# Cutting the shared expert's 704 features into five chunks of 128 and one mixed chunk

## The chip, the cores and the metric

The kernel runs on one core of a Trainium2 chip. The metric is the device time in microseconds (us) of one execution; three executions of the kernel before took 764.89, 766.68 and 769.17 us, with a median of 766.68 us. The core has five engines, each with its own instruction queue: PE (TensorE, matrix products; PEld is its loading of weights), DVE (VectorE), ACT (ScalarE), POOL (GpSimd) and SP (SyncE, which issues most DMAs). They wait for each other through semaphores.

## What is computed

One transformer layer on 2 x 1024 tokens of width 256: an attention branch and a feed-forward branch, both fed by the same normalised input, and added to it. The change lies in the shared expert of the feed-forward branch, a gated MLP with 704 hidden features that every token goes through:

```python
def ffn(inp):                                   # (2, 1024, 256)
    x = w_norm * inp * rsqrt(mean(inp * inp) + 1e-6)
    ...                                         # router: top 4 of 32 experts, 128 slots for each expert
    y = einsum('ecf,efh->ech', silu(g) * u, w_down)         # 32 experts of 176 features
    ...                                         # each token gathers its 4 rows of y, times their weights
    sh = silu(x @ sw_gate) * (x @ sw_up) @ sw_down          # sw_gate, sw_up: 256 x 704; sw_down: 704 x 256
    sh = sigmoid(x @ w_shared_gate) * sh
    return inp + out + sh
out = x + attention(xn) + ffn(xn)
```

All of it is in float32 but for the attention scores, which take split bfloat16 parts.

## The kernel before

The program has two parts. `attend` normalises, projects, routes the tokens and runs the attention in 8 groups of 4 heads (`pe_group`, L351); `feed_forward` (L920) does the rest. Between them all engines meet.

**The shared expert's layout.** The 704 features are cut into six chunks `f`, five of 118 and one of 114 (`FCH`, L40), the most even cut that fits 128 partitions. The 2048 tokens are cut into four blocks `b` of 512. For one chunk of one block, `gate_up_piece` (L200) multiplies 118 columns of weights by 512 tokens, twice for the gate (the 256 input features stand in two halves, `c`) and twice for the up part: four matmuls, which leave 118 x 512 gate values in one PSUM bank and as many up values in the bank beside it. A float32 matmul stands in the trace as two instructions, so a chunk is eight. ACT then takes the gate's silu (L1178), DVE multiplies it by the up part into `shid` (L1248), and later `shared_tail` (L1041) contracts the six chunks with `sw_dn` (L1057, six matmuls for each 128 tokens).

**When it runs.** Chunks 0 and 1 of block 0 are slipped into the last attention group as 16 half matmuls of 256 tokens (L379 to L386). Chunks 2 to 5 of block 0 open `feed_forward` on PE, with the transposition of the first expert's tokens (`tokens_T`) between chunks 4 and 5. Then come the 32 experts (`gate_up`, `hidden_T`, `down`), whose rows and weights SP loads two experts at a time into two buffers; the load of the next two waits for the `gate_up` of the two before (L1113). Then PE runs block 1's six chunks, the tail of block 0, block 2's chunks, the tail of block 1, block 3's chunks, and the tails of blocks 2 and 3 (L1219 to L1226). From the chunk of index 4 on, `shared_gate_up` waits until DVE has emptied the banks of the chunk two before it (L1035).

**Around it.** After each tail DVE runs `mix` (L1269): for each of the block's four tiles of 128 tokens it adds the shared expert's and the attention's part and then the four expert rows (L1287) that POOL's indirect DMAs gather (L1144). There are three buffers for gathered rows, so POOL gathers tile t when DVE is done with tile t-3. DVE's products of the next block stand behind the whole `mix` in its queue (L1297 to L1299). At the start of the experts, DVE inverts the softmax sums, SP writes them back (L1106), and POOL and DVE scale the attention's output beside the experts; DVE waits for POOL's copy before the third expert's product (L1261).

**The shared weights' loads.** SP issues them during the first attention group (L501 to L504): one DMA for the gate, one for the up part, six for the rows of `sw_down`. In its queue the next attention group's bias DMAs (`bias`, L339) stand behind them.

## Time and profile before

| What | us |
|---|---|
| median of three executions (764.89 to 769.17) | 766.68 |
| span of the profiled execution, first to last instruction | 761.7 |
| PE busy in the span | 675.9 (89%) |
| DVE, ACT, POOL busy | 459.1, 371.1, 240.6 |
| chunks 2 to 5 of block 0 and the first two experts, 506.00 to 523.88 | 17.88, PE busy 17.07 |
| experts, 523.88 to 612.94 | 89.06, PE busy 80.77, DMA share 0.88 |
| block 1's chunks and the first half of block 0's tail, 612.94 to 642.20 | 29.26, PE busy 29.26 |
| from there to the same point of block 1's tail, 642.20 to 679.02 | 36.82, PE busy 36.39 |
| and of block 2's, 679.02 to 715.89 | 36.87, PE busy 36.40 |
| the rest, 715.89 to 761.7 | 45.81, PE busy 22.41 |

The page gives the profiled execution's span and no time of its own; the 5.0 us between its span and the median of the runs lie before its first and behind its last instruction. Stages are cut at times that the profile's views show. A busy engine is not always the bound: the chain of work that ended last, which the profile follows back from the last instruction, tells which work the end waited for.

### The profile page before, as it was taken

To read this page: it belongs to the slowest core of one execution; us is meant where nothing else is said; L and a number is where in the kernel's file an instruction comes from. 1 tells how busy PE (TensorE), PEld (TensorE's weight loads), DVE (VectorE), ACT (ScalarE), POOL (GpSimd) and SP (SyncE) were. 2 spreads that over 40 slices of the span, in tenths; PEclk is the share of its full clock that TensorE was granted. 3 is DMA by queue.
4 is the path that set the end of the run, shared out by engine and by line. 5 is a ranking of instruction groups with operands and counts; after the bars stand their busy time and mean duration, and the time that the engine had idled before them with its cause. 6 is when DMAs were issued, how large, how long until landed. Compare 5 with 4: busy or idle time off the path is not lost. (4 is left out here: it accounts for less than half of the span.)

```text
span 761.7 us, 10672 instructions
## 1 busy us (share of the span) xinstructions
PE 675.9 (89%) x3148; PEld 296.9 (39%) x3148; DVE 459.1 (60%) x659; ACT 371.1 (49%) x767; POOL 240.6 (32%) x237
## 2 busy tenths in 40 slices
PE   2676875999999999899999999999889999999970
PEld 1333541223323223223223223335666646474750
DVE  6834789788888888768888883013323323434433
ACT  2471341577777777667777777862233320101000
POOL 7238123987777000000000000002223161717171
PEclk9898896799999999999999999999999999999995
DMA  8389423843706024051140600037999821306297
GB/s 261 143 219 217 113 75 79 143 144 102 206 16 107 7 48 66 3 91 23 34 80 1 112 1 2 1 64 191 279 262 286 252 87 35 117 25 114 32 93 83
DMA packets 77925, 80.22 MB, mean 105 GB/s; under 512 B 12217, under 2 KB 71508, under 8 KB 76146
## 3 DMA queue, kind: packets, MB, share of 16 engines
q1 hardware_dynamic: 70642, 66.70, 35.4%
q0 software_dynamic: 6144, 12.61, 9.3%
q8 instruction: 28, 0.46, 0.2%
q10 hardware_dynamic: 1088, 0.26, 0.2%
q14 instruction: 23, 0.19, 0.1%
HBM read 53.97 MB, written 29.36 MB: 109 GB/s over the span
## 5 line engine op out<-in xcount | busy, mean ns | idle before, releaser
L312 DVE TENSOR_REDUCE mx<-psum 128x1 f32<-128x1024 f32 x263 | 309.9, 1218 | 72.7 <-PE psum L297 71.8
L408 ACT ACTIVATE prob<-psum 128x512 f32<-128x512 f32 x512 | 265.3, 603 | 87.2 <-PE psum L373 84.9
L297 PE MATMUL psum<-k_mem,q_mem 96*128 96x512 bf16 x526 | 200.4, 396 | 23.2 <-DVE mx L312 14.6
L373 PE MATMUL psum<-q_mem,k_mem 98*128 98x512 bf16 x512 | 192.9, 386 | 2.9 <-issue 2.8
L397 PE MATMUL psum<-prob,v_stack 128*32 128x512 f32 x1024 | 138.5, 610 | 0.7 <-ACT prob L408 0.7
L373 PEld LDWEIGHTS psum<-q_mem,k_mem 98*128 98x128 bf16 x512 | 48.9, 98 | 160.7 <-ACT prob L408 115.7
L1135 POOL COPY k_mem<-wide 128x1024 f32<-128x1024 f32 x8 | 8.3, 1035 | 274.7 <-DMA wide<-k_mem 274.7
L202 PE MATMUL psum<-xfT,sw_gu 128*118 128x512 f32 (+2 forms) x208 | 86.6, 561 | 3.1 <-DVE mx L312 1.2
L1144 POOL DMA_INDIRECT q_mem<-slot_y,slot x64 | 64.9, 1014 | 70.3 <-DVE res L1287 49.0
L297 PEld LDWEIGHTS psum<-k_mem,q_mem 96*128 96x128 bf16 x526 | 51.4, 101 | 81.2 <-DVE mx L312 27.1
L1248 DVE TENSOR_TENSOR prob<-k_mem,psum 118x512 f32<-118x512 f32 (+1 forms) x24 | 16.4, 687 | 94.5 <-ACT k_mem L1178 94.5
L632 POOL DMA_INDIRECT slot_x<-xf,slot x64 | 62.4, 975 | 20.2 <-issue 19.2
L1178 ACT ACTIVATE k_mem<-psum 118x512 f32<-118x512 f32 (+1 forms) x24 | 14.2, 597 | 86.8 <-PE psum L202 86.7
L202 PEld LDWEIGHTS psum<-xfT,sw_gu 128*118 128x118 f32 (+1 forms) x208 | 37.3, 181 | 48.7 <-issue 43.7
L1287 DVE SCALAR_TENSOR_TENSOR res<-q_mem,wsel,res 128x256 f32<-128x256 f32 x64 | 30.8, 485 | 26.1 <-DMA q_mem<-slot_y,slot 24.2
L1263 DVE TENSOR_TENSOR k_mem<-k_mem,psum 128x176 f32<-128x176 f32 x32 | 10.8, 338 | 57.4 <-ACT k_mem L1164 57.4
L1009 PE MATMUL psum<-q_mem,k_mem 128*128 128x352 f32 x128 | 43.5, 461 | 0.7 <-ACT k_mem L1152 0.7
L1057 PE MATMUL psum<-sw_dn,prob 118*128 118x256 f32 x192 | 42.8, 379 | 0.0
L397 PEld LDWEIGHTS psum<-prob,v_stack 128*32 128x32 f32 x1024 | 20.4, 108 | 54.5 <-ACT prob L408 43.7
L1057 PEld LDWEIGHTS psum<-sw_dn,prob 118*128 118x128 f32 x192 | 36.4, 190 | 6.8 <-issue 1.9
L1137 POOL TENSOR_TENSOR wide<-wide,k_mem 128x1024 f32<-128x1024 f32 x8 | 18.8, 2349 | 60.5 <-DVE k_mem L1265 60.5
L1158 ACT COPY k_mem<-psum 128x256 f32<-128x256 f32 x32 | 11.9, 373 | 45.2 <-DMA slot_y<-k_mem 35.1
(155 smaller groups left out, 544.0 us busy)
## 6 DMA issues: line engine op xcount, KB each, us to landing
k_mem<-k_parts SPq DMA_DIRECT2D x54, 128.0 KB, 7.3
q_mem<-in_L_ffn_w_gate_dram SPq DMA_DIRECT2D x16, 352.0 KB, 4.1
q_mem<-in_L_ffn_w_up_dram SPq DMA_DIRECT2D x16, 352.0 KB, 4.9
q_mem<-in_L_ffn_w_down_dram SPq DMA_DIRECT2D x16, 352.0 KB
v_stack<-v_wide SPq DMA_DIRECT2D x9, 512.0 KB, 9.6
slot_x<-prob SPq DMA_DIRECT2D x8, 512.0 KB
v_wide<-v_stack SPq DMA_DIRECT2D x16, 256.0 KB, 3.5
q_mem<-slot_x SPq DMA_DIRECT2D x16, 256.0 KB, 3.6
```

The source lines that it names most:

```text
L202: return pe.matmul(psum[0:FCH[f], shared_bank(b, f) + s, lo:lo + n], sw_gu[:, c, s, FOFF[f]:FOFF[f] + FCH[f]], xfT[:, c, N * b + lo:N * b ...
L297: ins = pe.matmul(psum[:, bank + kh, :], q_stack[0:SROWS, mod % 3, j, P * qt:P * (qt + 1)], k_stack[0:SROWS, mod % 3, j, N * kh:N * (kh + ...
L312: dve.tensor_reduce(mx[:, w:w + 1], pair, AX.X, ALU.max).then_inc(mbank_free, 1)
L373: pe.matmul(psum[:, 4 + (off + u) % SBANKS, :], k_stack[0:KROWS, buf, j, P * kt:P * (kt + 1)], q_stack[0:KROWS, buf, j, N * qh:N * (qh + 1 ...
L397: last = pe.matmul(psum[32 * j:32 * (j + 1), 4 + SBANKS, :], v_stack[:, buf, kt, j, :], prob[:, (off * STEPS + s) % 3, j, :], start=(kt == ...
L408: act.activation(prob[:, (off * STEPS + s) % 3, j, :], psum[:, 4 + (off + u) % SBANKS, :], ACT.Exp, scale=SCALE).then_inc(exp_done, 1)
L632: pool.indirect_dma_start(out=slot_x, out_offset=bass.IndirectOffsetOnAxis(ap=slot[:, k, t:t + 1], axis=0), in_=xf[:, t, :], in_offset=Non ...
L1009: last = pe.matmul(psum[:, 2 + r % 2, 0:2 * FF], xbT[r % 2][:, c, :], wgu[:, r, c, :, :].rearrange("p s f -> p (s f)"), start=(c == 0), st ...
L1057: last = pe.matmul(psum[:, 6 + i, HID * t:HID * (t + 1)], shid[0:FCH[f], NF * (b % 2) + f, P * tt:P * (tt + 1)], sw_dn[0:FCH[f], f, :], st ...
L1137: pool.tensor_tensor(attT[:, g, :], attT[:, g, :], den[1], ALU.mult).then_inc(norm_ok, 1)
L1144: pool.indirect_dma_start(out=rows[t % 3][:, k, :], out_offset=None, in_=v["slot_y"], in_offset=bass.IndirectOffsetOnAxis(ap=slot[:, k, t: ...
L1287: ins = dve.scalar_tensor_tensor(res[:, tile, :], rows[tile % 3][:, k, :], wsel[:, k, tile:tile + 1], res[:, tile, :], ALU.mult, ALU.add)
```

## The change

The features are now cut into five chunks of 128 and a sixth that holds the last 64 gate features and the last 64 up features side by side. In `sw_gu` the order of a row's 1408 columns becomes: 640 gate columns of full chunks, 64 gate columns, 64 up columns, 640 up columns, so that columns 640 to 767 are the mixed chunk's weights. Its two matmuls give the gate on PSUM partitions 0 to 63 and the up part on 64 to 127 of the same bank; ACT writes the silu from partitions 0 to 63 to partitions 64 to 127 of its buffer, and DVE multiplies on partitions 64 to 127. The contraction takes all 128 partitions of every chunk; for the mixed one, rows 0 to 63 of `sw_dn` are set to zero once, by a memset on POOL at the start of the program. The up weights are loaded by two DMAs (one of 64 columns, so in runs of 256 bytes), the rows of `sw_down` by two instead of six.

```diff
--- before.py
+++ after.py
@@ -37,8 +37,9 @@
 EXPERTS, TOPK, FF, CAP = 32, 4, 176, 128
 SLOTS = EXPERTS * CAP
 FS = 704
-FCH = [118] * 5 + [114]
-FOFF = [118 * i for i in range(6)]
+NFULL = FS // P
+FREST = FS - NFULL * P
+NF = NFULL + 1
 FHALF = FF // 2
 BLK = TOK // N
 TPB = N // P
@@ -93,8 +94,8 @@
         k_stack = k_mem[:, :].bitcast(BF16).rearrange("p (b j t) -> p b j t", b=3, j=GH)
         v_stack = sb("v_stack", [P, 3, KT, GH, 32])
         prob = sb("prob", [P, 3, GH, N])
-        sw_gu = sb("sw_gu", [P, HC, 2, FS])
-        sw_dn = sb("sw_dn", [FCH[0], len(FCH), HID])
+        sw_gu = sb("sw_gu", [P, HC, 2 * FS])
+        sw_dn = sb("sw_dn", [P, NF, HID])
         ident = sb("ident", [P, P])
         before = sb("before", [P, P], BF16)
         ones_b = sb("ones_b", [P, P], BF16)
@@ -199,7 +200,9 @@
 
 def gate_up_piece(pe, psum, sw_gu, xfT, b, f, s, c, lo=0, n=N):
 
-    return pe.matmul(psum[0:FCH[f], shared_bank(b, f) + s, lo:lo + n], sw_gu[:, c, s, FOFF[f]:FOFF[f] + FCH[f]],
+    at = s * (FS + FREST) + P * f if f < NFULL else P * NFULL
+    w = sw_gu[:, c, at:at + P]
+    return pe.matmul(psum[:, shared_bank(b, f) + s, lo:lo + n], w,
                      xfT[:, c, N * b + lo:N * b + lo + n], start=(c == 0), stop=(c == HC - 1))
 
 
@@ -264,7 +267,7 @@
     scattered = sem("scattered")
 
     mats = [(v["pq"], v["aq"]), (v["pk"], v["ak"]), (v["pv"], v["av"]), (v["po"], v["ao"])]
-    CONSTS = 11
+    CONSTS = 12
 
     plan = schedule()
     jobs = [e for e in plan if e[0] in JOBS]
@@ -378,7 +381,7 @@
                     av_step(pe, G, off, s - 1, peel)
                 if j == 0 and peel == "last":
                     if s == 0:
-                        pe.wait_ge(late_in, 16 * (2 + len(FCH)))
+                        pe.wait_ge(late_in, 16 * 5)
                         pe.wait_ge(mbank_free, UNITS * GROUPS + EARLY)
                     f, part, part_of_n, c = s // 8, s // 4 % 2, s // 2 % 2, s % 2
                     ins = gate_up_piece(pe, psum, v["sw_gu"], xfT, 0, f, part, c, N // 2 * part_of_n, N // 2)
@@ -498,10 +501,13 @@
             load_v(sp, 1, 1)
             load_v(sp, 2, 2)
             sgu = v["sw_gu"]
-            sp.dma_start(sgu[:, :, 0, :], v["sw_gate"].rearrange("(c p) f -> p c f", p=P)).then_inc(late_in, 16)
-            sp.dma_start(sgu[:, :, 1, :], v["sw_up"].rearrange("(c p) f -> p c f", p=P)).then_inc(late_in, 16)
-            for i, (o, n) in enumerate(zip(FOFF, FCH)):
-                sp.dma_start(v["sw_dn"][0:n, i, :], v["sw_down"][o:o + n, :]).then_inc(late_in, 16)
+            up_src = v["sw_up"].rearrange("(c p) f -> p c f", p=P)
+            sp.dma_start(sgu[:, :, 0:FS], v["sw_gate"].rearrange("(c p) f -> p c f", p=P)).then_inc(late_in, 16)
+            sp.dma_start(sgu[:, :, FS:FS + FREST], up_src[:, :, P * NFULL:FS]).then_inc(late_in, 16)
+            sp.dma_start(sgu[:, :, FS + FREST:2 * FS], up_src[:, :, 0:P * NFULL]).then_inc(late_in, 16)
+            sp.dma_start(v["sw_dn"][:, 0:NFULL, :],
+                         v["sw_down"][0:NFULL * P, :].rearrange("(f p) h -> p f h", p=P)).then_inc(late_in, 16)
+            sp.dma_start(v["sw_dn"][P - FREST:P, NFULL, :], v["sw_down"][NFULL * P:FS, :]).then_inc(late_in, 16)
             for h in range(2):
                 bias(sp, 1, 1, h)
             with sp.Fori(0, (GROUPS - 2) // 3) as it:
@@ -513,7 +519,7 @@
                     load_v(sp, (G + 2) % GROUPS, (off + 2) % 3)
                     for h in range(2):
                         bias(sp, G + 1, (off + 1) % 3, h)
-            sp.wait_ge(late_in, 16 * 8)
+            sp.wait_ge(late_in, 16 * 5)
             sp.wait_ge(zero_out, 16 * 9)
 
             sp.wait_ge(stack_in[GROUPS % 3], 16 * STACK_DMAS * (GROUPS // 3 + 1))
@@ -548,6 +554,7 @@
                       allow_small_or_imprecise_dtypes=True).then_inc(const_ok, 1)
             for i in range(2):
                 pool.memset(v_stage[:, i, :, :, HD:32], 1.0).then_inc(const_ok, 1)
+            pool.memset(v["sw_dn"][0:P - FREST, NFULL, :], 0.0).then_inc(const_ok, 1)
             pool.wait_ge(const_ok, CONSTS)
             for buf in range(2):
                 pool.memset(k_stack[SROWS:KROWS, buf, :, :], 1.0).then_inc(ones_ok, 1)
@@ -974,10 +981,9 @@
     ysb = [take(HID) for _ in range(2)]
     den = [take(SEQ) for _ in range(2)]
     rc = take(GROUPS * SEQ // 32)
-    ssilu = [take(N)[0:FCH[0], :] for _ in range(2)]
+    ssilu = [take(N) for _ in range(2)]
     ET = EXPERTS // 4
-    NF = len(FCH)
-    shid = v["prob"][0:FCH[0], :, :, :].rearrange("p a b n -> p (a b) n")
+    shid = v["prob"][:, :, :, :].rearrange("p a b n -> p (a b) n")
 
     rows = [qm[:, 1024 * i:1024 * (i + 1)].rearrange("p (k h) -> p k h", k=TOPK) for i in range(3)]
     ro = den[0][:, 0:N]
@@ -1033,7 +1039,7 @@
         i = NF * b + f
         if i >= 4:
             pe.wait_ge(shid_ok, i - 1)
-        for s in range(2):
+        for s in range(2 if f < NFULL else 1):
             for c in range(HC):
                 last = gate_up_piece(pe, psum, sw_gu, xfT, b, f, s, c)
         last.then_inc(sgu_ps, 1)
@@ -1055,7 +1061,7 @@
                 tt = 2 * i + t
                 for f in range(NF):
                     last = pe.matmul(psum[:, 6 + i, HID * t:HID * (t + 1)],
-                                     shid[0:FCH[f], NF * (b % 2) + f, P * tt:P * (tt + 1)], sw_dn[0:FCH[f], f, :],
+                                     shid[:, NF * (b % 2) + f, P * tt:P * (tt + 1)], sw_dn[:, f, :],
                                      start=(f == 0), stop=(f == NF - 1))
             last.then_inc(sh_ps, 1)
             if n:
@@ -1175,7 +1181,9 @@
                     act.wait_ge(sgu_ps, i + 1)
                     if i >= 2:
                         act.wait_ge(shid_ok, i - 1)
-                    act.activation(ssilu[i % 2][0:FCH[f], :], psum[0:FCH[f], shared_bank(b, f), :], ACT.Silu).then_inc(ssilu_ok, 1)
+                    to, of = (ssilu[i % 2], psum[:, shared_bank(b, f), :]) if f < NFULL else (
+                        ssilu[i % 2][P - FREST:P, :], psum[0:FREST, shared_bank(b, f), :])
+                    act.activation(to, of, ACT.Silu).then_inc(ssilu_ok, 1)
 
             def out_resonance(b):
                 act.wait_ge(ro_ps, b + 1)
@@ -1238,15 +1246,15 @@
             def shared_hidden(b):
                 for f in range(NF):
                     i = NF * b + f
-                    n = FCH[f]
+                    lo, up = (0, shared_bank(b, f) + 1) if f < NFULL else (P - FREST, shared_bank(b, f))
                     if i == 3:
                         dve.wait_ge(sums_in, 16 * GH)
                         dve.reciprocal(rc, rc).then_inc(recip_ok, 1)
                     dve.wait_ge(ssilu_ok, i + 1)
                     if b >= 2:
                         dve.wait_ge(sh_ps, 2 * (b - 1))
-                    dve.tensor_tensor(shid[0:n, NF * (b % 2) + f, :], ssilu[i % 2][0:n, :],
-                                      psum[0:n, shared_bank(b, f) + 1, :], ALU.mult).then_inc(shid_ok, 1)
+                    dve.tensor_tensor(shid[lo:P, NF * (b % 2) + f, :], ssilu[i % 2][lo:P, :],
+                                      psum[lo:P, up, :], ALU.mult).then_inc(shid_ok, 1)
 
             def hidden_out(e, r, drained):
                 dve.wait_ge(hidT_ps, e + 1)
```

Two places in the queues show it. On PE, at the start of `feed_forward` (L202 and L205 are the shared expert's matmuls, L1001 and L1007 the transposition of an expert's tokens, L1009 and L1015 an expert's gate and up), before:

```order
L202 MATMUL psum<-xfT,sw_gu 118x512 x12
L1001 MATMUL psum<-ident,q_mem 128x128 x2
L202 MATMUL psum<-xfT,sw_gu 114x512 x4
L1009 MATMUL psum<-q_mem,k_mem 128x352 x2
L1001 MATMUL psum<-ident,q_mem 128x128 x2
L1009 MATMUL psum<-q_mem,k_mem 128x352 x2
```

Four matmuls, the gate and the up part of 114 features, stand between the first expert's transposition and its gate and up. Now:

```order
L205 MATMUL psum<-xfT,sw_gu 128x512 x12
L1007 MATMUL psum<-ident,q_mem 128x128 x2
L205 MATMUL psum<-xfT,sw_gu 128x512 x2
L1015 MATMUL psum<-q_mem,k_mem 128x352 x2
L1007 MATMUL psum<-ident,q_mem 128x128 x2
L1015 MATMUL psum<-q_mem,k_mem 128x352 x2
```

The last chunk of block 0 has two matmuls instead of four, and what follows stands as before. On SP, at the loads of the shared weights (the rows of `q_mem<-nmT` are the next group's bias), before:

```order
L336 DMA v_stack<-v_wide 128x8x128 x2
L501 DMA sw_gu<-in_L_ffn_sw_gate_dram 128x2x704
L502 DMA sw_gu<-in_L_ffn_sw_up_dram 128x2x704
L504 DMA sw_dn<-in_L_ffn_sw_down_dram 118x256 x5
L504 DMA sw_dn<-in_L_ffn_sw_down_dram 114x256
L343 DMA q_mem<-nmT 2x16x32 x8
```

Eight DMAs stand between the attention's own loads and the bias. Now:

```order
L339 DMA v_stack<-v_wide 128x8x128 x2
L505 DMA sw_gu<-in_L_ffn_sw_gate_dram 128x2x704
L506 DMA sw_gu<-in_L_ffn_sw_up_dram 128x2x64
L507 DMA sw_gu<-in_L_ffn_sw_up_dram 128x2x640
L508 DMA sw_dn<-in_L_ffn_sw_down_dram 128x5x256
L510 DMA sw_dn<-in_L_ffn_sw_down_dram 64x256
L346 DMA q_mem<-nmT 2x16x32 x8
```

Five DMAs instead of eight stand ahead of the bias.

## Rows read from the trace of the kernel before

**Rows 1.** The page: its first line, the chain that ended last by line, one DMA group.

```profile
span 761.7 us, 10672 instructions
...
PE psum L202 8%; DMA q_mem<-in_L_ffn_w_up_dram 5%; DMA q_mem<-slot_y,slot 3%; PE psum L1057 3%; PE psum L1009 3%; PE psum L1028 2%; DVE res L1287 2%; PE psum L1046 1%; POOL q_mem L1144 1%; PE psum L1001 1%; DMA q_mem<-in_L_ffn_w_down_dram 1%; SPq L1085 0%; SPq L1082 0%; PE psum L1018 0%; DVE res L1275 0%
...
v_wide<-v_stack SPq DMA_DIRECT2D x16, 256.0 KB, 3.5
```

**Rows 2.** That chain in order of time, the shared expert's places: start us, us, what.

```profile
517.10 3.43 PE psum L202 x8
...
524.81 4.26 DMA q_mem<-in_L_ffn_w_up_dram
...
612.94 20.60 PE psum L202 x48
633.54 3.43 PE psum L1046 x8
...
656.37 13.99 PE psum L202 x32
```

**Rows 3.** Groups by shape (count, busy us, mean ns, idle before, releaser).

```profile
L202 PE MATMUL psum<-xfT,sw_gu 128*118 128x512 f32 x144 | 63.0, 594 | 1.9 <-PEq L437 1.0 <-DVE prob L1248 0.9
...
L202 PEld LDWEIGHTS psum<-xfT,sw_gu 128*118 128x118 f32 x176 | 31.7, 182 | 41.2 <-issue 36.1 <-DVE prob L1248 2.6
...
L1057 PEld LDWEIGHTS psum<-sw_dn,prob 118*128 118x128 f32 x160 | 30.3, 189 | 6.0 <-issue 1.9
```

**Rows 4.** Timeline where the experts begin: start us, us, engine, instruction [idle before].

```profile
520.57 0.60 ACT L1178 ACTIVATE k_mem<-psum 114x512 f32<-114x512 f32 x1 [2.79 <-PE psum L202]
...
521.75 0.32 ACT L1164 ACTIVATE k_mem<-psum 128x176 f32<-128x176 f32 x1 [0.59 <-PE psum L1009]
...
524.32 1.04 POOL L1135 COPY k_mem<-wide 128x1024 f32<-128x1024 f32 x1 [274.72 <-DMA wide<-k_mem]
...
526.43 0.34 DVE L1263 TENSOR_TENSOR k_mem<-k_mem,psum 128x176 f32<-128x176 f32 x1 [1.53 <-ACT k_mem L1164]
...
527.89 0.40 DVE L1255 COPY k_mem<-psum 88x256 f32<-88x256 f32 x1
...
529.61 1.03 PE L1028 MATMUL psum<-q_mem,k_mem 88*128 88x256 f32 x4
```

**Rows 5.** That place, a window: us, busy by engine, PEclk, DMA share, GB/s.

```profile
522.00:524.00 2.00, 1.60 (x7) 1.13 (x8) 0.34 (x1) 0.46 (x3) 0.00 (x0) 1.00 0.08 14
```

**Rows 6.** Timeline of DVE and POOL in the shared blocks.

```profile
634.21 0.69 DVE L1248 TENSOR_TENSOR prob<-k_mem,psum 114x512 f32<-114x512 f32 x1 [2.75 <-ACT k_mem L1178]
...
683.52 1.00 POOL L1144 DMA_INDIRECT q_mem<-slot_y,slot  x1 [16.10 <-DVE res L1287]
...
720.38 1.00 POOL L1144 DMA_INDIRECT q_mem<-slot_y,slot  x1 [16.14 <-DVE res L1287]
```

**Rows 7.** Timeline of PE and PEld in the second and in the last attention group.

```profile
183.78 0.38 PE L373 MATMUL psum<-q_mem,k_mem 98*128 98x512 bf16 x1
...
489.07 0.40 PEld L202 LDWEIGHTS psum<-xfT,sw_gu 128*118 128x118 f32 x2
...
489.29 0.60 PE L202 MATMUL psum<-xfT,sw_gu 128*118 128x256 f32 x2
```

**Rows 8.** Timeline of SP's queue at the shared weights' loads.

```profile
150.60 0.51 SPq L502 DMA_DIRECT2D sw_gu<-in_L_ffn_sw_up_dram  x1
151.15 13.90 SPq L504 DMA_DIRECT2D sw_dn<-in_L_ffn_sw_down_dram  x6
165.10 13.12 SPq L343 DMA_DIRECT2D q_mem<-nmT  x8
```

**Rows 9.** What SP's queue waited for from 150 to 190 us: total, times, longest.

```profile
SPq L343 <- DVE nmT L324: 7.4, 1, 7.4
```

**Rows 10.** Timeline of POOL at the start of the program.

```profile
2.88 0.31 POOL L544 MEMSET wq<- 64x256 f32 x1
...
14.52 2.38 POOL L561 TENSOR_TENSOR res<-res,wide 128x1024 f32<-128x1024 f32 x1 [1.80 <-DVE wide L841]
```

## The prediction

> **What bounds the kernel now.** I read the chain of waits first, then its pieces in order of time. The profiled span is 761.7 us, and the shared expert's gate and up matmuls (L202) are the costliest line of the chain, 8% of the span [rows 1]. The chain shows where they stand on it: 8 instructions in 3.43 us just before the first expert, 48 in 20.60 us for block 1, 32 in 13.99 us for block 2 (and the same again at 693.24 for block 3) [rows 2]. The first two are back to back: 20.60 / 48 = 3.43 / 8 = 0.429 us each. So in each of the four blocks PE sets the pace through the last chunks, and what those matmuls lose the chain loses, unless something that stood just behind takes over. What does not depend on PE there are the experts' loads and POOL's gathers; the timelines of both places are the next thing to read [rows 4 to 6].
>
> The times reported are longer than the span: the median of the runs is 766.68, so 766.68 - 761.7 = 5.0 us lie outside it. The change touches none of that, so I take the difference off the span and put the 5.0 back. The three runs differ by 4.3 us among themselves, about 0.3% to either side of the median; less than 0.5% (3.8 us) is about what a measurement can't tell from no change.
>
> **Matmuls removed.** A chunk is four matmuls, eight instructions. The mixed chunk has two matmuls, four instructions, of the same 512 columns. It is the last chunk of each block, so it never falls into the half matmuls of the attention. Four blocks lose 4 x 4 = 16 instructions of 0.429 us: 1.72 us a block, 6.86 us in all. The other matmuls keep their count and the columns that move through, only more outputs (128 for 118) and more summed rows (128 for 118); the back-to-back rate of L1046, which has 128 of both, is 3.43 / 8 = 0.429 us too [rows 2].
>
> **Weight loads get 10 columns wider.** 118 columns load in 182 ns, 128 (L1057) in 189 [rows 3]: +7 ns. In the chunks a load lies beneath a matmul of 429 ns, so it costs nothing. The tightest place is the last attention group, where a half matmul's first load starts at 489.07 and its matmul at 489.29 [rows 7]: 220 ns for what will be 189. Nothing, then; if all 32 loads there stuck out by 7 ns, 0.2 us.
>
> The row says that loads run beneath matmuls: 48 instructions take 20.60 us with nothing left for the loads. The Trainium skill, "TensorE: Matmul & The Clock Gate", section "Part 3: Packing small matmuls — row/col tiling", says that a weight load overlaps a running matmul only when it goes to other rows of the array. Here both use the same rows, so by that rule the loads would stand in the open; the trace does not agree, and I go by the trace. What the rule would make of the time is a rival below.
>
> **The mixed chunk's silu and product.** The gate and up part now have half the partitions and the same 512 elements each. No row shows ACT writing to other partitions than it reads. The nearest are the old chunk's, 0.60 us [rows 4] and 0.69 [rows 6], and I take these; half of them is the lower bound, twice the upper. In blocks 1 to 3, L1046's 3.43 us cover both: DVE's product starts at 634.21, ends at 634.90, and the first matmul that wants it comes after L1046, at 636.97 [rows 2, 6], 2.07 us later. Twice both durations would add 1.3 us, still covered. In block 0 the silu ends at 521.17 and ACT's next work on the chain starts at 521.75 [rows 4]: 0.58 us of room against 0.60 at the upper bound. So 0, at worst 0.02 us.
>
> **Where the experts begin, block 0's 1.72 us.** PE reaches the first expert earlier, and with it the second expert's gate and up, which release the next load, the one that lands 4.26 us after 524.81 [rows 2]. The DMA engines are nearly idle just before (share 0.08 from 522 to 524 [rows 5]), so the load can move into that gap. What does not move is POOL's copy, which waits for written-back softmax sums: 524.32 to 525.36 [rows 4]. DVE waits for it before the third expert's product, now at 526.43; that would like to start at 524.71 and can't before 525.36, so it is 0.65 us late. Behind it in DVE's queue stands the copy at 527.89 [rows 4], which comes 0.65 us late too: at 526.82 in place of 526.17, ending by 527.22. PE wants it at 529.61 - 1.72 = 527.89 [rows 4]. So 0.67 us remain, and the whole 1.72 us should pass on to the end of the experts. The least is 0.
>
> **Blocks 1 to 3, 1.72 us each.** Behind each tail DVE mixes and the gathers follow. POOL has waited 16.10 and 16.14 us before the first gather of such a stretch [rows 6], for DVE; that gather is released by DVE's work, which comes 1.72 us earlier with PE. Its buffer order is unchanged. In the last stretch, from 720.38 on, gathers set the pace alone; they start after block 3's chunks, so all four savings come before them. I take all three at 1.72; the least is 0 where the gathers' own queue is still draining.
>
> **Loads of the shared weights.** The 64-column piece has 256 runs of 256 bytes; no row shows such a load. The nearest is v_wide's, 256 KB in runs of 512 bytes, landing after 3.5 us [rows 1]. The six loads of `sw_down` kept SP for 13.90 us and the up part for 0.51 [rows 8]; four DMAs now take their place. At 0.51 each they take 2 us, at 13.90 / 6 = 2.3 each 9.3: less than the 14.4 now, either way. Behind them stand only the next group's bias DMAs, four of which wait 7.4 us for DVE in any case [rows 9] and end at 178.22 [rows 8], while the group's first scores start at 183.78 [rows 7]. So SP's gain of some 5 to 12 us ends in that wait: 0.
>
> **Memset.** One more on POOL, 0.31 us like those of 64 x 256 beside it, ahead of work that then waits 1.80 us for DVE [rows 10]: 0. Waits on the load semaphore change their number only.
>
> **Sum.** 4 x 1.72 = 6.9 us: a span of 754.8 and a time of **759.8 us**.
>
> **Rivals.**
> *The experts keep block 0's part.* The stage is crowded with transfers, and DVE's late copy leaves only 0.67 us. If the loads or that copy hold PE back, the experts end at the old time: 3 x 1.72 = 5.2 us, so 761.5. For it: the wait for POOL is fixed in time. Against: the empty gap from 522 to 524.
> *The gathers take over.* If the gathers of later tiles still drain when the next stretch wants them, blocks 2 and 3 give nothing: 3.4 us, so 763.2. For it: the final stretch is paced by gathers. Against: POOL's 16 us of waiting in each stretch.
> *No gain.* Some work beside PE that the chain hides is as late as PE in every block: 766.7. Against it: the 0.429 us rate, which leaves PE no gap.
> *Slower.* The small runs make the shared weights' loads so slow that the second group's bias is late, and each microsecond more stalls the attention. It decides from the point where the loads run over the 7.4 us wait and the 5.6 us behind it (183.78 - 178.22), less a landing of some 2 to 4 us: about 10 us longer than now. To be 0.5% slower than before it must also eat the 6.9 gained and 3.8 more: 21 us longer, so 35 in place of 14.4, and a time over 770.5. Against it: the piece is 64 KB, a quarter of what v_wide's DMA lands in 3.5 us. The Trainium skill, "DMA: Bandwidth & Descriptors", section "Specifications", wants at least 512 bytes in a transfer for full rate and so speaks against this split; no run yet shows its price here.
> *Weight loads in the open.* A mechanism in which each chunk matmul waits for its load: 16 x (0.429 + 0.182) = 9.8 us saved, and 192 remaining loads longer by 7 ns, 1.3 us lost; 8.4 less, so 758.2. Against it: the 20.60 us for 48. The rule of the Trainium skill named above would come out so.
>
> **How the numbers follow.** Forecast 0.68; experts keep block 0's part 0.15; gathers 0.08; no gain 0.03; slower 0.04; loads in the open 0.02. The range runs from the forecast less the runs' spread of 2.3 us, 757.5, to just over the gathers' case, 763.5; outside it lie the cases of no gain and slower, 0.07, and some disturbance of the measurement. Faster by over 0.5% means below 762.85: the forecast, the experts' case and the open loads, 0.85, less 0.03 for the spread, as 761.5 is only 1.3 us under the line. Same: gathers, no gain and that 0.03, 0.14. Slower: 0.04.
>
> **What would show it.** In the changed kernel's profile the chunk matmuls should be 192 instructions, not 208, at the same 0.429 us. The chain's pieces should read 4 for 8 before the first expert, 44 for 48 in 18.9 us, 28 for 32 in 12.3. The stretches between DVE's mixes should shrink from 36.8 to about 35.1 us and the experts' stage keep its length. The loads' issue should end well before 165 us. I am wrong in the first place if the experts' stage is longer by up to 1.7 us, in the second if a stretch keeps its 36.8 us with a longer wait for a gather, in the third if the second attention group's first scores wait for the bias.

## The result and the profile after

The changed kernel takes 761.5 us (median of 16 runs) against 766.75 for the kernel before (16 runs beside them): a ratio of 0.9929, 95% interval 0.9905 to 0.9954, so 5.4 us less, between 3.5 and 7.3. The forecast was 759.8, range 757.5 to 763.5, faster: the time lies in the range, 1.7 us over the forecast. Two repeats of the same kernel, below, gave 0.9862 and 0.9869. The ratios leave out runs over 1.5% above the fastest of the same kernel; the medians keep them.

The profile of the first execution is a puzzle at first sight: its span is no shorter than the one before [rows 1]. The page's first line and the chain by line:

```profile
span 762.6 us, 10637 instructions
...
PE psum L205 8%; DMA q_mem<-in_L_ffn_w_up_dram 5%; PE psum L1063 3%; PE psum L1015 3%; DMA q_mem<-slot_y,slot 2%; PE psum L1034 2%; POOL q_mem L1150 2%; DVE res L1295 1%; PE psum L1052 1%; PE psum L1007 1%; DMA q_mem<-in_L_ffn_w_down_dram 1%; SPq L1091 0%; SPq L1088 0%; PE psum L1024 0%; DVE res L1283 0%
```

The program's lines have moved: the chunk matmuls are L205 (L202 before), attention's output projection L1052 (L1046), `sw_down` L1063 (L1057), DVE's sums of gathered rows L1295 (L1287). The chain in order of time, at the shared expert's places (start us, us, what), is the counterpart of [rows 2]:

```profile
510.02 12.23 PE psum L205 x24
...
522.48 1.72 PE psum L205 x4
...
618.53 18.88 PE psum L205 x44
637.41 3.43 PE psum L1052 x8
...
660.22 12.28 PE psum L205 x28
...
695.56 12.28 PE psum L205 x28
```

4 for 8, 44 for 48, 28 for 32 and again: every piece of the chain has lost its four instructions at 0.429 us (18.88 / 44). The first line is the other side: 24 instructions that took 10.53 us in before (506.35 to 516.88) now take 12.23, and 1.70 us are gone again.

To see where the rest of a span goes I cut each profile at the same events, in us: up to the first attention scores ("start"); the attention, up to the second part's first chunk matmul; from there to SP's third load of an expert's tokens (`q_mem<-slot_x`, the first that waits for PE to be done with a buffer), "block 0", which holds the row of 24 matmuls shown beside it; the experts, up to block 1's first chunk matmul; block 1 up to DVE's first mix; the two stretches between mixes; the rest. Without the 24 the columns add up to the span.

| execution | start | attention | (the 24) | block 0 | experts | block 1 | mix to mix | mix to mix | rest | span |
|---|---|---|---|---|---|---|---|---|---|---|
| before | 135.82 | 370.53 | 10.53 | 17.53 | 88.89 | 29.43 | 36.82 | 36.87 | 45.81 | 761.7 |
| before, again | 135.05 | 370.18 | 10.53 | 17.52 | 92.52 | 29.43 | 36.88 | 36.92 | 46.80 | 765.3 |
| before, third | 134.77 | 369.15 | 10.53 | 17.53 | 89.73 | 29.43 | 36.78 | 36.92 | 46.99 | 761.3 |
| after | 137.81 | 372.21 | 12.23 | 17.52 | 90.83 | 27.70 | 35.09 | 35.34 | 46.10 | 762.6 |
| after, again | 137.04 | 372.20 | 12.23 | 17.52 | 91.49 | 27.70 | 35.08 | 35.16 | 46.11 | 762.3 |
| after, third | 136.29 | 369.88 | 10.54 | 15.83 | 90.40 | 27.70 | 35.07 | 35.21 | 45.92 | 756.3 |

Three kinds of column stand apart. Block 1 and the two stretches are nearly the same in every execution of a kernel, and there the change is worth 1.73, 1.69 to 1.81 and 1.53 to 1.76 us: the 1.72 forecast. Start, attention and experts differ between executions of one kernel by 1 to 4 us, and the profile of "after" caught a late start (2.0 us more than before) and a long attention (1.7) beside 1.9 more in the experts. Block 0 has two values, and they go with the 24 matmuls. The windows of that place tell why (us, busy by engine, PEclk, DMA share, GB/s). Before:

```profile
506.00:508.00 2.00, 1.65 (x4) 0.83 (x5) 0.00 (x0) 1.72 (x3) 0.00 (x0) 1.00 0.12 8
```

The first profile after:

```profile
510.00:512.00 2.00, 1.98 (x3) 0.97 (x4) 0.09 (x1) 1.99 (x3) 0.00 (x0) 0.52 0.22 20
512.00:514.00 2.00, 2.00 (x5) 0.76 (x4) 1.19 (x2) 0.36 (x1) 0.00 (x0) 0.63 0.73 36
514.00:516.00 2.00, 2.00 (x6) 0.89 (x5) 0.00 (x0) 0.57 (x1) 0.00 (x0) 1.00 0.83 158
```

The third profile after:

```profile
506.00:508.00 2.00, 1.83 (x5) 0.90 (x6) 0.00 (x0) 1.86 (x3) 0.00 (x0) 1.00 0.19 18
```

In the first profile after, the granted clock falls to about half (the 1.2 GHz level) as the second part begins and is back at 514 us; 24 matmuls lose 1.70 us, just what block 0 had gained. In the third it stays at 1.00 and block 0 is 1.70 shorter. So the execution that the profile shows is one of the poorer ones (764.36 us, the second longest of the 16), and the 16 runs are what counts.

### The profile page after: what moved, and what is told of

Its sections match the earlier page's. It is cut to its first block and busy times, and to the rows that moved or that the text cites. A ratio compares the mean times of both kernels' runs of the same rounds, so it can differ in the third digit from the quotient of the medians.

```text
span 762.6 us, 10637 instructions
## 1 busy us (share of the span) xinstructions
PE 673.5 (88%) x3131; PEld 297.8 (39%) x3132; DVE 459.6 (60%) x659; ACT 371.1 (49%) x767; POOL 241.5 (32%) x238
## 5 line engine op out<-in xcount | busy, mean ns | idle before, releaser
L205 PE MATMUL psum<-xfT,sw_gu 128*128 128x512 f32 (+1 forms) x192 | 81.4, 568 | 3.2 <-DVE mx L315 1.2
L1256 DVE TENSOR_TENSOR prob<-k_mem,psum 128x512 f32<-128x512 f32 (+1 forms) x24 | 16.4, 687 | 90.2 <-ACT k_mem L1186 90.1
L205 PEld LDWEIGHTS psum<-xfT,sw_gu 128*128 128x128 f32 x192 | 36.8, 194 | 44.5 <-issue 39.5
L1186 ACT ACTIVATE k_mem<-psum 128x512 f32<-128x512 f32 (+1 forms) x24 | 14.2, 595 | 81.8 <-PE psum L205 81.8
L1295 DVE SCALAR_TENSOR_TENSOR res<-q_mem,wsel,res 128x256 f32<-128x256 f32 x64 | 30.8, 485 | 26.6 <-DMA q_mem<-slot_y,slot 24.7
L1015 PE MATMUL psum<-q_mem,k_mem 128*128 128x352 f32 x128 | 43.5, 461 | 0.7 <-ACT k_mem L1158 0.7
L1063 PE MATMUL psum<-sw_dn,prob 128*128 128x256 f32 x192 | 42.7, 379 | 0.0
L1063 PEld LDWEIGHTS psum<-sw_dn,prob 128*128 128x128 f32 x192 | 36.6, 190 | 6.6 <-issue 1.9
```

Of the source, the lines that this page charges most:

```text
L205: return pe.matmul(psum[:, shared_bank(b, f) + s, lo:lo + n], w, xfT[:, c, N * b + lo:N * b + lo + n], start=(c == 0), stop=(c == HC - 1))
L1015: last = pe.matmul(psum[:, 2 + r % 2, 0:2 * FF], xbT[r % 2][:, c, :], wgu[:, r, c, :, :].rearrange("p s f -> p (s f)"), start=(c == 0), st ...
L1063: last = pe.matmul(psum[:, 6 + i, HID * t:HID * (t + 1)], shid[:, NF * (b % 2) + f, P * tt:P * (tt + 1)], sw_dn[:, f, :], start=(f == 0), ...
L1295: ins = dve.scalar_tensor_tensor(res[:, tile, :], rows[tile % 3][:, k, :], wsel[:, k, tile:tile + 1], res[:, tile, :], ALU.mult, ALU.add)
```

## The experiments

### The same two kernels again

No edit: the changed kernel twice more, the one before twice more.

> The changed kernel once more. Theory A (every block passes its 1.72 us on; the 12.23 us for 24 instructions at 510.02 in the first profile of it is a chance fall of the granted clock): ratio to the kernel before 0.991, and a profile in which the first 24 chunk matmuls take 10.3 to 10.6 us again, unless the clock falls in it too. Theory B (block 0's part is always lost where the experts begin): ratio 0.993, and the first 24 take 12.2 us, or the experts' stage is again 91 and not 89 us long.

> The kernel before, for a second profile of it. Theory A: its granted clock may also fall to half at the start of the second part, since it stands idle there as long as the changed one; its experts' stage (89.06 us in the first profile) varies by 1 to 2 us from one execution to the next. Theory B: 24 instructions in 10.5 us and the experts in 89.1 us, as in the first.

> The kernel before, a third profile. If the fall of the clock at the start of the second part is chance in both kernels, 24 instructions take 10.5 or 12.2 us, and the experts' stage lies between 88 and 92.5 us as in all profiles so far; if it belongs to the changed kernel alone, 10.5.

> The changed kernel, a third profile. Chance: 24 instructions in 10.5 or 12.2 us, the first attention group's scores from 135.3 to 137.8 us, the experts 88 to 92.5 us, the stretches between mixes 35.1 us. If the fall belongs to the changed kernel: 12.2 us for the third time.

Measured against the runs of before beside them: after 757.06 us, 0.9862 (0.9824 to 0.9901), and 756.02 us, 0.9869 (0.9799 to 0.994, two runs); before 767.24 us, 0.9996 (0.9954 to 1.0039), and 764.81 us, 0.9997 (0.9961 to 1.0034). The three ratios of the changed kernel, weighed by their runs, give (16 x 0.9929 + 6 x 0.9862 + 2 x 0.9869) / 24 = 0.9907, 7.1 us; the forecast was 6.86. The first measurement's 5.4 alone is thus no sign of a missing term. But the first two intervals, 0.9905 to 0.9954 and 0.9824 to 0.9901, do not overlap: the measurements scatter by more than their intervals say, so that 7.1 lies so near to 6.86 is in part luck, and the argument rests on the stretches.

The first repeat met neither theory as it was put: its ratio is below both, and its profile shows the signs named for theory B, 12.23 us for the 24 and 91.49 us for the experts. The third profile, with 10.54 us, shows that the 12.23 is not always there.

### Does block 0's part pass through the experts?

The mixed chunk's matmuls of block 0 alone are run five times, 16 instructions more than the changed kernel.

```diff
-        for s in range(2 if f < NFULL else 1):
+        for s in range(2) if f < NFULL else [0] * (5 if b == 0 else 1):
```

> The changed kernel, with the mixed chunk's two matmuls of block 0 done five times over (the same result): 4 x 4 instructions of 0.429 us = 6.87 us more on PE just before the first expert, nothing else changed. Theory A: all of it reaches the end, some 768.4 us, ratio to the kernel before 1.002, and the experts' stage keeps its length of 89 to 91 us. Theory B (what PE does there is hidden by the experts' loads and by POOL's copy): the stage gets shorter by part of the 6.9 us, and the time stays at 761.5 to 765, ratio 0.993 to 0.998.

Measured: 768.3 us, 1.0019 (0.9977 to 1.006). The chain of waits (start us, us, what):

```profile
518.85 8.59 PE psum L205 x20
```

1.72 has become 8.59 us: 6.87 more on the chain. SP's loads carry it on. SP's timeline of the third and fourth load of an expert's up weights, first in the third execution of the changed kernel:

```profile
522.92 0.51 SPq L1091 DMA_DIRECT2D q_mem<-in_L_ffn_w_up_dram  x1
527.57 0.51 SPq L1091 DMA_DIRECT2D q_mem<-in_L_ffn_w_up_dram  x1
```

And with block 0's mixed chunk run five times:

```profile
531.72 0.51 SPq L1091 DMA_DIRECT2D q_mem<-in_L_ffn_w_up_dram  x1
536.33 0.51 SPq L1091 DMA_DIRECT2D q_mem<-in_L_ffn_w_up_dram  x1
```

From the start of the 24 (506.17 and 508.10) they are 16.75 and 21.40 us away in the changed kernel, 23.62 and 28.23 here: 6.87 and 6.83 later. Whether some of it is made up further on is less sure: the experts take 88.04 us here, the shortest of all, and 88.8 to 93.4 in every other profile (table below), so 2 to 3 of the 6.87 us could be. Between the kernels of the result's table the same loads move by 1.71 us (524.81 - 506.35 = 18.46 before [rows 2]) and 1.67. So the rival "the experts keep block 0's part" falls for the first loads. For the whole stage the bound is weaker, since it varies by 5 us: the nine profiles with one round of the mixed chunk in block 0 give a mean of 90.6 us, the three of before and the one with 208 instructions 90.8. The mean is not longer, as it would be had the stage kept the 1.72; a part of it could hide in the scatter. The prediction's own sign for this rival, a stage longer by up to 1.7 us, can't decide it either: the first profile after is longer by 1.94, but before's own three differ by 3.6.

### Do the gathers take over in blocks 1 to 3?

The mixed chunk's matmuls run three times in blocks 1 to 3, 8 instructions, 3.43 us, more in each.

```diff
-        for s in range(2 if f < NFULL else 1):
+        for s in range(2) if f < NFULL else [0] * (3 if b else 1):
```

> The changed kernel, with the mixed chunk's two matmuls of blocks 1, 2 and 3 done three times over: 2 x 4 x 0.429 = 3.43 us more in each block, 10.3 in all. Theory A: all of it reaches the end, some 771.8 us, ratio 1.0065, each stretch between DVE's mixes 38.5 us. Rival (gathers set the pace of the blocks): the stretches stay near 35 to 37 us with less waiting for a gather, and the time stays under 767 us.

Measured: 770.46 us, 1.0016 (0.9982 to 1.005). By time it missed the expectation: 1.0065 lies above the interval. The scatter of runs (764.9 to 776.9) can hardly tell such sizes apart. The stretches can: 31.13, 38.54 and 38.62 us where the changed kernel has 27.70, 35.07 to 35.09 and 35.16 to 35.34, 3.43, 3.45 to 3.47 and 3.28 to 3.46 more. In a stretch that the gathers paced, more PE work would have cost nothing. POOL's gathers in the first profile after (start us, us, instruction, idle before and releaser), the counterpart of [rows 6], agree:

```profile
685.65 1.00 POOL L1150 DMA_INDIRECT q_mem<-slot_y,slot  x1 [14.38 <-DVE res L1295]
...
720.99 0.99 POOL L1150 DMA_INDIRECT q_mem<-slot_y,slot  x1 [14.53 <-DVE res L1295]
```

They wait 14.38 and 14.53 us for DVE where they waited 16.10 and 16.14: what PE gained came off POOL's idle time. This rival falls too.

### Is it the count of matmuls, and nothing else of the change?

The mixed chunk's matmuls run twice in every block: 208 instructions as before, and all else (weights of 128 columns, silu and product on 64 partitions, loads, memset) as in the changed kernel.

```diff
-        for s in range(2 if f < NFULL else 1):
+        for s in range(2) if f < NFULL else [0] * 2:
```

> The changed kernel with the mixed chunk's matmuls done twice in all four blocks, so that PE has as many chunk matmuls as before (208 instructions), and all else is as changed. Theory A: the four blocks are back at the old stretches of 36.8 us, and only the early memset's 0.24 us and what it does to the clock stand against the kernel before: ratio 1.000 to 1.003. Rival (the wider weight loads, the half-partition silu and product or the new loads cost or give something): a stretch that differs from 36.8 by over 0.2 us, or a ratio under 0.997 or over 1.005.

Measured: 767.87 us, 1.0027 (0.9999 to 1.0056). The stretches are those of before's three profiles to 0.07 us: 29.41, 36.81, 36.93, and 17.54 in block 0. In the chain:

```profile
615.99 20.60 PE psum L205 x48
...
659.40 14.00 PE psum L205 x32
```

Loads of 128 columns and of 118 give the same 20.60 and 13.99 to 14.00 [rows 2]. So the whole gain of the blocks is the count, and the other edits cost the blocks nothing.

### The memset

The changed kernel starts later in all three of its profiles (136.3 to 137.8 against 134.8 to 135.8). My suspect was the one step at the start, the memset of 64 x 256 zeros that I had put at nothing. Timeline of POOL and DVE there, in the profile before:

```profile
5.65 7.07 POOL L553 MEMSET k_mem<- 2x4096 bf16 x2
...
10.15 0.17 DVE L821 SCALAR_TENSOR_TENSOR small<-mv,small 128x8 f32<-128x8 f32 x1
10.35 2.39 DVE L822 TENSOR_SCALAR small<-small 128x8 f32<-128x8 f32 x1
```

And in the first profile after:

```profile
5.53 0.30 POOL L557 MEMSET sw_dn<- 64x256 f32 x1
5.89 7.07 POOL L560 MEMSET k_mem<- 2x4096 bf16 x2
...
10.01 2.98 DVE L829 TENSOR_SCALAR small<-small 128x8 f32<-128x8 f32 x1
13.23 4.71 DVE L848 TENSOR_SCALAR wide<-res,mv,small 128x256 f32<-128x256 f32 x8
```

An operation on 8 elements of each partition takes 2.39 us, where the one ahead of it takes 0.17, and ends where POOL's two memsets of ones do (5.65 + 7.07 = 12.72; 5.89 + 7.07 = 12.96). So DVE, whose normalised rows POOL was shown waiting for [rows 10], was itself held up by POOL's memsets. One memset more pushes both on: DVE's normalising starts at 13.23 instead of 12.98, and ACT's first copy of its transposes at 15.81 instead of 15.57. The Trainium skill, "SBUF — State Buffer", section "Who interferes with whom", says that DVE in its modes with two ports, which `tensor_scalar` can enter, and GpSimd share a pair of ports that one of them holds for a whole instruction while the other is fully blocked. These rows agree: the `TENSOR_SCALAR` waits, the `SCALAR_TENSOR_TENSOR` beside it does not.

Two edits tell how much hangs on it: the memset moved behind POOL's first two adds, where POOL idles 13 us, and four memsets in place of one. (`link` makes POOL wait for the end of the operation before it goes on.)

```diff
-    CONSTS = 12
+    CONSTS = 11
...
-            pool.memset(v["sw_dn"][0:P - FREST, NFULL, :], 0.0).then_inc(const_ok, 1)
...
             residual(1)
+            link(pool.memset(v["sw_dn"][0:P - FREST, NFULL, :], 0.0))
```

> The changed kernel with its memset of the zero rows moved on POOL to behind the two residual additions, where POOL then waits 13 us. Theory (DVE's 8-element multiply-add on line 822 can't run until POOL's memsets are done, so the early memset's 0.24 us are on the path, and the shift moves where the granted clock falls): that instruction ends at 12.75 and not 12.99 us, DVE's first normalising at 12.98, the first attention group's scores start near 135.0 to 135.8 as in the kernel before, and not at 137.0 to 137.8 as in the four profiles with the early memset; ratio to before 0.989 to 0.992. Rival (the 2 us by the first attention group are the clock's chance alone): the scores start anywhere from 135 to 138.

```diff
-    CONSTS = 12
+    CONSTS = 11
...
-            pool.memset(v["sw_dn"][0:P - FREST, NFULL, :], 0.0).then_inc(const_ok, 1)
+            for _ in range(4):
+                link(pool.memset(v["sw_dn"][0:P - FREST, NFULL, :], 0.0))
```

> The changed kernel with the early memset done four times, each waited for. Theory (DVE waits for POOL): some 1.2 us more ahead of POOL's two long memsets, DVE's multiply-add ends at about 14.2 instead of 12.99, and all behind it moves by as much. Rival (POOL's work there is covered): it ends at 12.99 and takes 2.7 to 3.0 us, as with one memset.

Measured: 758.06 us, 0.9885 (0.9844 to 0.9926) with the late memset, 759.63 us, 0.9917 (0.9867 to 0.9966) with four. With the late one ACT's copy is back at 15.57. With four it comes at 16.36, 0.79 us after before's and not the 1.3 by which POOL's memsets of ones come later (6.97 for 5.65), since DVE's small operation now falls at the end of the first of them and is done ahead of the second; the large one behind it pays instead, 7.74 us for 4.71. The expectation, an end of the small operation near 14.2 us, was thus missed in its form. Timeline of POOL and DVE with four memsets:

```profile
5.53 1.39 POOL L558 MEMSET sw_dn<- 64x256 f32 x4
6.97 7.07 POOL L561 MEMSET k_mem<- 2x4096 bf16 x2
...
10.31 0.20 DVE L830 TENSOR_SCALAR small<-small 128x8 f32<-128x8 f32 x1
10.75 7.74 DVE L849 TENSOR_SCALAR wide<-res,mv,small 128x256 f32<-128x256 f32 x8
```

The blocking and its 0.24 us are thus real, and too small for the times to show. But my theory that the later attention (up to 2 us) comes from the memset fell: with the late one the attention still starts at 137.06, not at the 135.0 to 135.8 expected, and with four memsets it starts at 135.23, earlier than in before's own first profile. What goes with the start is the granted clock. A window of before, whose attention starts at 135.82:

```profile
32.00:36.00 4.00, 4.00 (x10) 2.00 (x9) 2.28 (x5) 2.10 (x4) 1.84 (x2) 0.80 0.00 0
```

Of the first profile after (137.81):

```profile
32.00:36.00 4.00, 4.00 (x8) 2.29 (x8) 2.24 (x4) 1.74 (x3) 1.61 (x2) 0.55 0.00 0
```

Of the run with the late memset (137.06):

```profile
32.00:36.00 4.00, 4.00 (x9) 2.32 (x8) 2.16 (x4) 1.32 (x3) 2.29 (x2) 0.61 0.04 11
```

And of the run with four memsets (135.23):

```profile
32.00:36.00 4.00, 4.00 (x11) 2.06 (x10) 2.31 (x4) 2.04 (x4) 1.24 (x2) 0.81 0.00 0
```

From 24 to 28 us the same four have 0.85, 0.67, 1.00 and 0.84, and all have 0.50 to 0.53 from 28 to 32: the low stretch lasts longer in the first profile after and comes later with the late memset. Why is not settled here.

### Moving what blocks DVE

If 0.3 us of memset costs 0.24, the 7.07 us of ones ahead of it cost more. Both are moved: the ones go into POOL's later gaps, one buffer at a time, and the zeros behind the first adds.

```diff
-    CONSTS = 12
+    CONSTS = 11
...
-            pool.memset(v["sw_dn"][0:P - FREST, NFULL, :], 0.0).then_inc(const_ok, 1)
             pool.wait_ge(const_ok, CONSTS)
-            for buf in range(2):
-                pool.memset(k_stack[SROWS:KROWS, buf, :, :], 1.0).then_inc(ones_ok, 1)
-                pool.wait_ge(ones_ok, buf + 1)
...
             residual(1)
+            link(pool.memset(v["sw_dn"][0:P - FREST, NFULL, :], 0.0))
...
+                    if n in (3, 7):
+                        pool.wait_ge(low_ok, n + 1)
+                        pool.memset(k_stack[SROWS:KROWS, n // 4, :, :], 1.0).then_inc(ones_ok, 1)
+                        pool.wait_ge(ones_ok, n // 4 + 1)
```

> The changed kernel with zero rows as in it (128 partitions in the contraction), its memset of them behind the residual additions, and POOL's two 3.5 us memsets of the ones in the two later gaps. Expected: DVE's multiply-add 0.17 us, the first projection copies 2.3 us earlier than in the kernel before, the stretches between mixes 35.1 us again (36.0 with the 64-partition contraction), so some 0.9 us for each of the blocks faster than that version; ratio to before 0.983 to 0.988.

A first form of it, with the ones moved in the same way, had no zeros at all: the mixed chunk's `sw_down` matmuls read only the 64 partitions that hold its product. Its edit there:

```diff
...
+                    lo = 0 if f < NFULL else P - FREST
...
-                                     shid[:, NF * (b % 2) + f, P * tt:P * (tt + 1)], sw_dn[:, f, :],
+                                     shid[lo:P, NF * (b % 2) + f, P * tt:P * (tt + 1)], sw_dn[lo:P, f, :],
...
```

> The changed kernel without zero rows (the mixed chunk's contraction takes partitions 64 to 127 alone, so no memset), and with POOL's two 3.5 us memsets of the ones moved from the start into two gaps where POOL waits (behind the split of the fourth and of the eighth projection). Theory (DVE is held by POOL): DVE's multiply-add takes 0.17 instead of 2.7 us, its normalising 2.7 to 4.7, the first attention group starts 2 to 4 us earlier than in the changed kernel, ratio to before 0.985 to 0.989; the contraction costs the same 216 ns an instruction. Rival (covered): no earlier start, ratio 0.991 to 0.993.

Measured: 757.47 us, 0.9879 (0.9826 to 0.9931), with the zeros; 756.57 us, 0.9876 (0.9839 to 0.9913), with 64 partitions. DVE's small operation is down to 0.17 us. Timeline of DVE in the run with 64 partitions:

```profile
10.29 0.17 DVE L829 TENSOR_SCALAR small<-small 128x8 f32<-128x8 f32 x1
10.71 4.71 DVE L848 TENSOR_SCALAR wide<-res,mv,small 128x256 f32<-128x256 f32 x8
```

ACT's copy comes at 13.29 (64 partitions) and 13.15 (zeros) instead of 15.57, 2.3 to 2.4 us earlier, and the attention starts at 133.15 and 132.95, the earliest of all profiles. A third profile with the ones moved, that of the next run, has the copy at 13.27 but the attention at 134.71, next to 134.77 in before's third, so how much of the 2.3 us gets so far is open. Both kernels beat the one before by about 9 us; against the changed kernel their ratios (0.9879 and 0.9876) don't stand apart from its 0.9929, 0.9862 and 0.9869, so an advantage over it shows at ACT's copy, not in the times.

The form with 64 partitions has a price of its own: the stretches between mixes are 35.97 us, 0.9 and 0.75 longer than with zeros (35.05 and 35.22), against the expectation of the same cost. Groups by shape of that kernel (count, busy us, mean ns, idle before):

```profile
L1064 PE MATMUL psum<-sw_dn,prob 128*128 128x256 f32 x160 | 38.0, 385 | 0.0
...
L1064 PE MATMUL psum<-sw_dn,prob 64*128 64x256 f32 x32 | 11.1, 428 | 0.0
```

Half the rows and the same columns, yet 428 ns against 385.

### Work to keep the clock up

The fall of the clock at the second part comes after waits of PE at the end of the attention. Timeline of PE in the first profile after, just before the fall:

```profile
508.00 1.06 PE L400 MATMUL psum<-prob,v_stack 128*32 128x512 f32 x8 [0.69 <-ACT prob L411]
510.02 2.86 PE L205 MATMUL psum<-xfT,sw_gu 128*128 128x512 f32 x3 [0.96 <-PEq L440]
```

Two matmuls whose result nobody reads were put into these two waits, on top of the kernel with moved memsets:

```diff
+            off, total = (GROUPS - 1) % 3, GH * STEPS * GROUPS
+            pe.wait_ge(exp_done, total - 2)
+            pe.matmul(psum[:, 4 + (off + GH * STEPS - 3) % SBANKS, 0:N // 2], ident[:, :], xfT[:, 0, 0:N // 2],
+                      start=True, stop=True)
             av_step(pe, GROUPS - 1, (GROUPS - 1) % 3, STEPS - 1, "last")
+            pe.matmul(psum[:, 4 + (off + GH * STEPS - 1) % SBANKS, :], ident[:, :], xfT[:, 0, 0:N], start=True, stop=True)
```

> The same with two matmuls into free banks where PE stands idle at the end of the attention (one of 256 columns while the last exponentials run, one of 512 before the engines meet). Theory (the clock falls at 510 us in some executions since PE stood idle 0.7 and 1.0 us there): no fall, the first 24 chunk matmuls take 10.5 us. Rival (chance, or the wait where the engines meet): 12.2 us in this profile too, as in four of the eight profiles of kernels with the mixed chunk so far.

Measured: 758.23 us, 0.99 (0.987 to 0.993); the waits shrink to 0.25 and 0.30 us, the clock stays at 1.00 and the 24 take 10.54 us. This settles nothing: the kernel under it kept its clock in its profile without the filler, and the time is no better. The stages of all the edited kernels, cut as above (the profiled execution of the late memset is a poor one: it took 765.5 us, its five others 753.7 to 759.9):

| execution | start | attention | (the 24) | block 0 | experts | block 1 | mix to mix | mix to mix | rest | span |
|---|---|---|---|---|---|---|---|---|---|---|
| block 0 x5 | 137.51 | 370.59 | 10.54 | 22.68 | 88.04 | 27.70 | 35.10 | 35.14 | 46.14 | 762.9 |
| blocks 1 to 3 x3 | 137.01 | 369.77 | 10.54 | 15.82 | 89.77 | 31.13 | 38.54 | 38.62 | 46.14 | 766.8 |
| late memset | 137.06 | 372.29 | 12.23 | 17.52 | 92.48 | 27.70 | 35.08 | 35.35 | 46.32 | 763.8 |
| four memsets | 135.23 | 373.32 | 10.54 | 15.82 | 89.56 | 27.70 | 35.08 | 35.23 | 46.26 | 758.2 |
| mixed chunk twice | 135.35 | 370.88 | 10.54 | 17.54 | 92.06 | 29.41 | 36.81 | 36.93 | 46.92 | 765.9 |
| 64 partitions | 133.15 | 369.63 | 12.23 | 17.52 | 88.87 | 28.29 | 35.97 | 35.97 | 46.40 | 755.8 |
| ones moved | 132.95 | 369.76 | 10.54 | 15.82 | 88.79 | 27.70 | 35.05 | 35.22 | 46.51 | 751.8 |
| filler | 134.71 | 371.06 | 10.54 | 15.82 | 93.35 | 27.70 | 35.13 | 35.17 | 46.06 | 759.0 |

## Why the prediction was right, and where it was not

**Matmuls removed: right.** 192 instructions at 0.429 us, and 1.7 us less wherever the trace is steady. The run with 208 instructions and all other edits gives the old stretches back, so the term is the count alone.

**Wider weight loads: right.** They take 190 to 194 ns on average, 182 before [rows 3], and the back-to-back rate did not move. In the last attention group the half matmuls kept their 381 ns. The rival of loads in the open would have changed 18.88 / 44; it falls. Groups by shape, first profile after:

```profile
L205 PE MATMUL psum<-xfT,sw_gu 128*128 128x512 f32 x160 | 71.8, 606 | 2.1 <-DVE prob L1256 1.1 <-PEq L440 1.0
...
L205 PEld LDWEIGHTS psum<-xfT,sw_gu 128*128 128x128 f32 x192 | 36.8, 194 | 44.5 <-issue 39.5 <-DVE prob L1256 2.7
...
L1256 DVE TENSOR_TENSOR prob<-k_mem,psum 64x512 f32<-64x512 f32 x4 | 2.8, 691 | 4.3 <-ACT k_mem L1186 4.3
L1186 ACT ACTIVATE k_mem<-psum 64x512 f32<-64x512 f32 x4 | 2.4, 588 | 4.4 <-PE psum L205 4.4
```

**Silu and product: right.** 588 and 691 ns on 64 partitions, against 598 and 688 on 114: the value taken, not the bounds of half or twice.

**Block 0: right up to the first loads.** The first freed loads come 1.67 to 1.71 us earlier where the clock holds. The third expert's product did come late behind POOL's copy. Timeline of DVE in the third execution after:

```profile
525.42 0.34 DVE L1271 TENSOR_TENSOR k_mem<-k_mem,psum 128x176 f32<-128x176 f32 x1 [2.40 <-POOL k_mem L1141]
...
526.87 0.40 DVE L1263 COPY k_mem<-psum 88x256 f32<-88x256 f32 x1
```

And of PE there:

```profile
527.27 0.44 PE L1007 MATMUL psum<-ident,q_mem 128*128 128x128 f32 x2 [0.65 <-DVE k_mem L1263]
...
527.76 1.03 PE L1034 MATMUL psum<-q_mem,k_mem 88*128 88x256 f32 x4
```

From the start of the 24 the copy ends at 21.10 us (527.27 - 506.17), where the forecast had 20.87 (527.22 - 506.35), and the matmul that reads it, L1034 (L1028 before), starts 0.49 us later, where the forecast left 0.67. The profile puts the wait of PE's transposition, at 527.27, down to that copy. But in the kernel `tokens_T` waits for its load and for ACT's copies of earlier tokens only, and in the run with blocks 1 to 3 three times the transposition starts ahead of DVE's copy:

```profile
528.25 0.44 PE L1007 MATMUL psum<-ident,q_mem 128*128 128x128 f32 x2 [1.07 <-DMA q_mem<-in_L_ffn_w_up_dram]
...
528.27 0.40 DVE L1263 COPY k_mem<-psum 88x256 f32<-88x256 f32 x1
```

So it waits for its load, as in before, and moves with it: it starts 22.77 to 22.99 us after the start of the 24 in before's three profiles, and 20.73 to 21.47 in the five with one round of the mixed chunk and a clock that held. What the forecast lacked is that POOL's copy moves about, from 17.3 to 19.0 us after the start of the 24. Where it was latest, in the run just shown, DVE's copy ends at 528.67 and its reader starts at 528.82; with four memsets 1.0 us was left. So the cover was there each time, but it was 0.15 to 1.0 us and no fixed 0.67.

**Blocks 1 to 3: right**, as the stretches and POOL's waits show.

**Loads of the shared weights: right.** The timeline of SP's queue after, the counterpart of [rows 8]:

```profile
145.59 5.74 SPq L505 DMA_DIRECT2D sw_gu<-in_L_ffn_sw_gate_dram  x1
151.37 0.47 SPq L506 DMA_DIRECT2D sw_gu<-in_L_ffn_sw_up_dram  x1
...
152.91 0.89 SPq L510 DMA_DIRECT2D sw_dn<-in_L_ffn_sw_down_dram  x1
```

What that queue waited for from 150 to 190 us (total, times, longest), for [rows 9]:

```profile
SPq L346 <- DVE nmT L327: 21.1, 2, 20.0
```

The up part and `sw_down` are issued in 2.4 us (151.37 to 153.80) for 14.4, and the bias behind them waits 20.0 us for DVE instead of 7.4: the gain ends in that wait, and in the first profile after no wait of PE from 150 to 200 us is for the bias. The small runs (L506) cost SP 0.47 us like the others, so the rival of late loads was far away.

**The memset: wrong.** The step "ahead of work that then waits 1.80 us for DVE, so 0" failed. It took POOL's wait for DVE as slack, and DVE was waiting for POOL, which the profile shows only as a long small operation. The cost was 0.24 us at ACT's first copy; if all of it reached the end, the sum would be 6.6. It can't be told from nothing in the times.

**Outside the span: mis-sized, without effect.** The 5.0 us that I put outside the span are 1.7 to 1.8 in every execution whose time and span are both known (the first profile after: 764.36 - 762.6 = 1.8). The rest was that before's profiled execution was quicker than the median. As a difference was added to the median, the forecast stayed.

**What the sum could not hold.** The granted clock at the start of the second part fell in 2 of the 3 profiles of the changed kernel and in none of the 3 of before; over all profiles of the two tables it fell in 4 of the 11 with the mixed chunk (the two, the late memset and the one with 64 partitions). Where it falls, block 0's part is gone. The waits ahead of it are the same 0.69 and 0.96 us in before and after. Whether the change makes the fall more frequent stays open; the runs do not settle it.

## What to carry to other kernels

Count matrix-engine instructions by how many chunks a dimension is cut into, not by the rows in each: a cut that fills the partitions and lets two short remainders share one instruction saved its 0.429 us for each of the twelve instructions of blocks 1 to 3, because the chain showed them back to back, and for the four of block 0 as far as the first loads, where the clock held. Before an operation is put down as hidden in another engine's wait, look at what that other engine is doing then: a small operation many times longer than its neighbours is a wait that no view names. And judge a change of 1% by the stretches that repeat to a tenth of a microsecond, since single spans here differ by 4 to 6 us between executions of one kernel.

## What the hardware did that was not expected

- POOL's memset of 2 x 4096 elements, 3.5 us each, holds up DVE's `TENSOR_SCALAR`: 0.17 us becomes 2.39 and 2.98 for 8 elements, and 4.71 becomes 7.74 for the normalising. The `SCALAR_TENSOR_TENSOR` just ahead of it keeps its 0.17.
- A matmul that contracts 64 partitions (64 to 127) among ones of 128 takes 428 ns for 256 columns, against 379 with the zeros left in. Filling with zeros was the faster way.
- Loads over 118 or 114 partitions took SP 13.90 / 6 = 2.3 us each to issue [rows 8], the `sw_down` rows of the five full chunks, over 128 partitions and in one DMA, 0.47. The Trainium skill, "DMA: Bandwidth & Descriptors", section "Why a DMA increments its semaphore by 16 and not by 1", says that a DMA is spread over the largest number of engines up to 16 that divides the outer dimension of both its sides; for 118 that is 2. The trace agrees: from 161 to 165 us of before, amid these loads, the DMA engines are busy 0.14 of the time at 48 GB/s, and from 157 to 161 us of the first profile after, amid the new ones, 0.83 at 273 GB/s. That this is what holds SP up is not shown: the gate's load, over 128 partitions, took SP 6.67 us before and 5.74 after.
- The granted clock fell to the 1.2 GHz level for some 4 us at the same place in some executions and not in others, with the same waits of PE ahead: 24 matmuls took 12.23 or 10.53 us.
